# A graph and linear-attention layer with routed experts: queries and root products move to the first stage, compact denominators

**Trace summary.** How to read it: one execution, slowest core, us unless ns; L and a number is a source line. 1 busy time by engine, 2 the same in 40 slices (tenths; PEclk the granted TensorE clock), 3 DMA queues, 4 the chain that set the end, 5 groups by cost and what they waited for, 6 DMA issues and landing times.

```text
span 2858.2 us, 36540 instructions
## 1 busy us (share of the span) xinstructions
PE 2654.6 (93%) x11788; PEld 2110.7 (74%) x11788; DVE 1820.9 (64%) x3671; ACT 874.2 (31%) x1539; POOL 1052.8 (37%) x1003
## 2 busy tenths in 40 slices
PE   2788898989899999999988999999999799999999
PEld 2566666766688888888866777777777577777777
DVE  1678778788522223222258787888888577777775
ACT  1444444444222222222222232233232132323232
POOL 1688878888300000000025555555555301111110
PEclk7899999999899999999999999999999899999999
DMA  9777787777654444444466667776665622323231
GB/s 370 239 214 228 218 257 195 198 218 203 201 202 177 177 177 182 191 186 177 178 258 207 216 224 241 236 241 217 217 214 174 244 89 89 133 88 132 88 132 44
DMA packets 160027, 548.13 MB, mean 192 GB/s; under 512 B 26184, under 2 KB 67528, under 8 KB 108768
## 3 DMA queue, kind: packets, MB, share of 16 engines
q1 hardware_dynamic: 77088, 400.26, 36.5%
q0 software_dynamic: 35840, 84.23, 14.3%
q10 hardware_dynamic: 47040, 62.92, 6.1%
HBM read 305.52 MB, written 241.83 MB: 192 GB/s over the span
## 4 chain that ended last, share of the span: by engine, by line
PE 45%; issue 29%; DMA 11%; POOL 7%; DVE 4%; ACT 2%; SPq 1%; POOLq 0%; ACTq 0%; DVEq 0%
PE bank L1128 37%; DMA agg_d<-O,eidx 9%; PE bank L1252 2%; DVE x2T_low L292 2%; PE bank L1299 1%; POOL agg_d L367 1%; POOL a_xn_rows_low L292 1%; PE bank L1154 1%; POOL G_low L292 1%; SPq L488 1%; DMA agg_d<-O 1%; POOL G L357 1%; PE bank L410 1%; PE bank L411 1%; POOL rs L653 1%
## 5 line engine op out<-in xcount | busy, mean ns | idle before, releaser
L357 POOL DMA_INDIRECT G<-y_d,esrc x80 | 85.2, 1065 | 904.3 <-issue 716.3
L1004 DVE RECIPROCAL pd<-bank 128x512 f32<-128x512 f32 x80 | 268.2, 3353 | 88.1 <-PE bank L1252 88.1
L367 POOL DMA_INDIRECT agg_d<-O,eidx x160 | 256.9, 1605 | 163.6 <-DMA agg_d<-O,eidx 105.9
L783 ACT ACTIVATE low<-bank,b1c 128x512 f32<-128x512 f32 x80 | 55.0, 688 | 531.8 <-PE bank L1128 523.7
L431 ACT COPY O<-bank 128x512 f32<-128x512 f32 x160 | 94.1, 588 | 399.6 <-PE bank L411 299.3
L292 DVE TENSOR_TENSOR hT_made_low<-low,hT_made_high 128x512 fp32r<-128x512 f32 x80 | 55.3, 691 | 233.5 <-ACT hT_made_high L789 233.5
L707 POOL TENSOR_SCALAR veps<-mv 128x1 f32<-128x1 f32 x80 | 25.1, 314 | 466.2 <-DVE mv L984 466.2
L1135 PE MATMUL bank<-ident,a_xn 128*128 128x128 f32 x320 | 57.0, 305 | 126.6 <-DVE a_xn L896 126.6
L1128 PE MATMUL bank<-xnT_high,Wq_high 128*128 128x512 f32 x320 | 157.5, 492 | 7.7 <-DMA xnT_low<-xnT_low_d 6.4
L292 POOL TENSOR_TENSOR G_low<-G,G_high_mix 128x512 fp32r<-128x512 f32 x80 | 131.2, 1640 | 81.2 <-ACT G_high_mix L424 81.2
L292 POOL TENSOR_TENSOR a_xn_rows_low<-a_xn,a_xn_rows_high 128x512 fp32r<-128x512 f32 x80 | 140.1, 1752 | 56.7 <-ACT a_xn_rows_high L735 56.7
(11 more groups left out here) (199 smaller groups left out, 8175.1 us busy)
## 6 DMA issues: line engine op xcount, KB each, us to landing
xnT_high<-xnT_high_d SPq DMA_DIRECT2D x40, 1024.0 KB, 8.8
xnT_low<-xnT_low_d SPq DMA_DIRECT2D x40, 1024.0 KB, 10.3
agg_d<-O SPq DMA_DIRECT2D x20, 1040.0 KB, 19.3
b_agg<-agg_d SPq DMA_DIRECT2D x20, 1040.0 KB, 6.8
a_x<-in_x SPq DMA_DIRECT2D x20, 1024.0 KB
xnT_high_d<-xnT_high ACTq DMA_DIRECT2D x20, 1024.0 KB
xnT_low_d<-xnT_low ACTq DMA_DIRECT2D x20, 1024.0 KB
agg_d<-zero ACTq DMA_DIRECT2D x20, 1024.0 KB
```

The costliest lines, as they stand in the source:

```text
L357: pool.indirect_dma_start(G[:, j, :], None, table, bass.IndirectOffsetOnAxis(ap=esrc[:, b, j:j + 1], axis=0)).then_inc(e_g[j], 16)
L367: pool.indirect_dma_start(agg, bass.IndirectOffsetOnAxis(ap=eidx[:, j, 0:1], axis=0), O[:, j, 0:width], None, compute_op=ALU.add).then_inc ...
L783: act.activation(low[:, o, :], bank[2 + o % 2][:, :], ACT.Tanh, bias=b1c[:, o:o + 1]).then_inc(b_th, 1)
L1004: dve.reciprocal(pd[:, :], bank[2][:, :]).then_inc(m_z, 1)
```

**Timings so far.**

| | before |
|---|---|
| median of three runs | 2856.57 us |
| the profiled execution, its time and its span | 2860.02 us, 2858.2 us |
| granted TensorE clock, mean | 0.969 |
| PE, DVE, ACT, POOL busy | 93%, 64%, 31%, 37% |
| instructions | 36540 |
| DMA moved | 548.13 MB, mean 192 GB/s |

**Computes.**

```python
def sage(x, src, dst, W_l, W_r, b):
    summed = segment_sum(x[src], dst)
    deg = segment_sum(ones, dst)
    return (summed / maximum(deg, 1)[:, None]) @ W_l.T + x @ W_r.T + b
xn = layernorm(x)
h = tanh(sage(xn, src, dst, W1_l, W1_r, b1))          # first round of edges
gnn = sage(h, src, dst, W2_l, W2_r, b2)               # second round of edges
q_phi = elu(q @ proj) + 1; k_phi = elu(k @ proj) + 1   # 8 heads of 64
kv = einsum('nhf,nhd->hfd', k_phi, v)
z = 1.0 / einsum('nhf,hf->nh', q_phi, k_phi.sum(0))
mix = (einsum('nhf,hfd,nh->nhd', q_phi, kv, z)) @ w_proj + b_proj
x = x + gnn + mix
return x + experts(layernorm(x))                      # one of 8 experts for each row
```

**Patch.** The first stage, now `nodes`, makes keys, query features and the root product (x W1_r) from the same transposed rows, and stores the last two in place of the transposed rows. `hidden` adds the stored root product on VectorE. `mix` reads query features, makes the denominators once a group in a compact form (48 rows), takes their reciprocal there, and spreads it with one matmul a tile. The key sums leave TensorE for additions on GpSimd. In `mix`, GpSimd's order becomes scatter, low half, gather, and the bias additions come one step later. Steps in the first stage lag up to seven behind the first one. The places of buffers and several loads move along.

```diff
+        LAG = ({"gather": 2, "stats": 4, "norm": 5, "build": 5, "high": 5, "sum": 6, "scatter": 7},
+               {"gather": 0, "build": 2, "high": 2, "sum": 3, "scatter": 4})
...
+                if active(t, 7, NT):
+                    turn7, k7 = lagged(turn, k, 7)
+                    b7, j7 = k7 // 4, k7 % 4
+                    for phase, buf, done in ((q_d, qbuf, a_qphi), (r_d, rbuf, a_re)):
+                        sp.wait_ge(done, t - 6)
+                        sp.dma_start(phase[2 * turn7 + b7].rearrange("p (c n) -> p c n", c=KC)[:, j7, :],
+                                     buf[:, 0, j7, :]).then_inc(a_qr[j7], 16)
+                if active(g, 0, NG) and j == 0 and not (isinstance(g, int) and g < 2):
...
+            def hid_in(turn, b):
+                g = 2 * turn + b
+                sp.dma_start(flat(rin, b), r_d[g]).then_inc(b_rin[b], 16)
+                sp.dma_start(bagg[:, b].rearrange("p j w -> p (j w)"), agg1_g[g]).then_inc(b_agg[b], 16)
...
+                if active(t, 4, NT):
+                    rows = 128 if not (isinstance(t, int) and t - 4 >= NT - TG) else (N - (NP - GROUP)) // TG
+                    pool.wait_ge(a_phi, t - 3)
+                    need(pool, a_ks, t - 4)
+                    pool.tensor_tensor(acc[0:rows, :], acc[0:rows, :], low[0:rows, k % 4, :], ALU.add
+                                       ).then_inc(a_ks, 1)
...
-            def step(turn, k):
+            def mix(turn, k):
                 t = 8 * turn + k
-                edge_gather(pool, 1, turn, k, y_d.ap())
                 edge_scatter(pool, 1, turn, k, agg2_d.ap(), D)
                 edge_low(pool, 1, turn, k)
-                if active(t, 7, NT):
-                    turn1, kk = lagged(turn, k, 7)
+                edge_gather(pool, 1, turn, k, y_d.ap())
+                if active(t, 8, NT):
+                    turn1, kk = lagged(turn, k, 8)
                     b, j = kk // 4, kk % 4
                     if j == 0:
                         pool.wait_ge(m_x[b], 16 * (turn1 + 1))
                     xr = mx_[:, b, j, :]
                     pool.tensor_tensor(xr, xr, bias[:, :], ALU.add).then_inc(m_xb, 1)
-            turns(pool, step, 7)
...
+                if active(t, 6, NT):
+                    turn6, k6 = lagged(turn, k, 6)
+                    qr = qbuf[:, 0, k6 % 4, :]
+                    act.wait_ge(a_qp, t - 5)
+                    need(act, a_qr[k6 % 4], 32 * (2 * turn6 + k6 // 4))
+                    act.activation(qr, bank[6][:, :], ACT.Relu, scale=-1.0).then_inc(a_qmin, 1)
+                    act.wait_ge(a_qmin, t - 5)
+                    act.activation(qr, qr, ACT.Exp, scale=-1.0).then_inc(a_qexp, 1)
...
+                if active(t, 6, NT):
+                    turn6, k6 = lagged(turn, k, 6)
+                    act.wait_ge(a_rp, t - 5)
+                    need(act, a_qr[k6 % 4], 32 * (2 * turn6 + k6 // 4))
+                    act.copy(rbuf[:, 0, k6 % 4, :], bank[4][:, :]).then_inc(a_re, 1)
...
+                    if o == 0:
+                        dve.wait_ge(b_rin[b], 16 * (turn + 1))
+                    dve.wait_ge(b_h, 4 * g + o + 1)
+                    dve.tensor_tensor(low[:, o, :], bank[2 + o % 2][:, :], rin[:, b, o, :], ALU.add
+                                      ).then_inc(b_hs, 1)
+                    if o >= 1:
+                        low_of(o - 1)
+                low_of(KC - 1)
...
+                if active(t, 3, NT):
+                    turn3, kk = lagged(turn, k, 3)
+                    dve.wait_ge(m_zb, t - 2)
+                    dve.tensor_tensor(low[:, kk % 4, :], phq[kk // 4][:, 0, kk % 4, :], bank[kk % 2][:, :],
+                                      ALU.mult).then_inc(m_qz, 1)
+                edge_build(dve, 1, turn, k)
+                if active(t, 0, NT) and k % 4 == 0:
+                    g = 2 * turn + k // 4
+                    dve.wait_ge(m_den, g + 1)
+                    need(dve, m_zl, g)
+                    dve.reciprocal(pd[0:STACK, :], bank[2][0:STACK, :]).then_inc(m_z, 1)
...
+            def nodes(turn, k):
+                t = 8 * turn + k
+                if active(t, 6, NT):
+                    turn6, k6 = lagged(turn, k, 6)
+                    b6, j6 = k6 // 4, k6 % 4
+                    cols6 = slice(j6 * P, (j6 + 1) * P)
+                    if j6 == 0:
+                        pe.wait_ge(a_tl, 4 * (2 * turn6 + b6 + 1))
+                    need(pe, a_qphi, t - 6)
+                    product(bank[6][:, :], lambda n, c: Wq[n][:, 0, c, cols6],
+                            lambda n, c: xT[n][:, b6, c, :]).then_inc(a_qp, 1)
+                if item(0, turn, k, "sum"):
+                    need(pe, a_tl, t - 2 if not isinstance(t, int) else min(t - 2, NT))
+                edge_pe(pe, 0, turn, k, bank[5][:, :])
                 if active(t, 3, NT):
-                    turn3, kk = lagged(turn, k, 3)
-                    first = isinstance(t, int) and t == 3
-                    final = isinstance(t, int) and t == NT + 2
-                    pe.wait_ge(a_xl, t - 2)
-                    pe.wait_ge(a_pl, t - 2)
+                    turn3, k3 = lagged(turn, k, 3)
+                    b3, j3 = k3 // 4, k3 % 4
+                    pe.wait_ge(a_tl, t - 2)
+                    need(pe, a_phi, t - 3)
+                    product(bank[7][:, :], lambda n, c: xT[n][:, b3, c, j3 * P:(j3 + 1) * P],
...
+                            lambda n, c: Wk[n][:, 0, c, :]).then_inc(a_kp, 1)
+                if active(t, 2, NT):
+                    turn2, k2 = lagged(turn, k, 2)
+                    pe.wait_ge(a_xn, t - 1)
+                    need(pe, a_tl, t - 2)
+                    need(pe, e_o, t - 5)
+                    turn_tile(bank[5], ax[:, k2 // 4, k2 % 4, :]).then_inc(a_tr, 1)
+                if active(t, 6, NT):
+                    if isinstance(t, int) and t == 6:
+                        pe.wait_ge(s_split, 4)
+                    need(pe, a_re, t - 6)
+                    product(bank[4][:, :], lambda n, c: W1r[n][:, 0, c, cols6],
+                            lambda n, c: xT[n][:, b6, c, :]).then_inc(a_rp, 1)
+                if active(t, 5, NT):
+                    k5 = (k - 5) % 8
+                    pe.wait_ge(a_pl, t - 4)
+                    pe.wait_ge(a_xl, t - 4)
+                    first = isinstance(t, int) and t == 5
+                    final = isinstance(t, int) and t == NT + 4
                     for c in range(KC):
                         for i, (l, r) in enumerate(THREE):
-                            pe.matmul(bank[c][:, :], axr[l][:, 0, kk % 4, c * P:(c + 1) * P],
...
-                                      aph[r][:, 0, kk % 4, :], start=first and i == 0,
-                                      stop=final and i == 2, skip_group_check=True)
-                    cols = slice(2, 4) if isinstance(t, int) and t - 3 >= NT - TG else slice(0, 2)
-                    for n in range(2):
-                        last = pe.matmul(bank[4][0:2, :], valid[:, cols],
-                                         aph[n][:, 0, kk % 4, :], start=first and n == 0,
-                                         stop=final and n == 1, skip_group_check=True)
+                            last = pe.matmul(bank[c][:, :], axr[l][:, 0, k5 % 4, c * P:(c + 1) * P],
+                                             aph[r][:, k5 % 2, :], start=first and i == 0,
+                                             stop=final and i == 2, skip_group_check=True)
                     last.then_inc(a_T, 1)
-                if active(t, 0, NT):
-                    pe.wait_ge(a_tl, t + 1)
-                    need(pe, a_phi, t)
-                    product(bank[6][:, :], lambda n, c: xT[n][:, b, c, j * P:(j + 1) * P],
-                            lambda n, c: Wk[n][:, 0, c, :]).then_inc(a_kp, 1)
-            turns(pe, keys, 3, last=1)
+            turns(pe, nodes, 6, head=5)
...
-                                lambda n, c: xT[n][:, b, c, :], stop=False)
+                        need(pe, b_hs, 4 * g + o - 1)
                         if o == 0:
                             pe.wait_ge(b_al, 4 * (g + 1))
-                        product(ph, lambda n, c: W1l[n][:, 0, c, o * P:(o + 1) * P],
-                                lambda n, c: baT[n][:, 0, c, :], start=False).then_inc(b_h, 1)
-            group_turns(pe, hidden, 1)
-            pe.wait_ge(s_wq, 32)
-            pe.wait_ge(b_th, 4 * NG)
-            pe.wait_ge(b_yo, 4 * NG)
+                        product(bank[2 + o % 2][:, :], lambda n, c: W1l[n][:, 0, c, o * P:(o + 1) * P],
+                                lambda n, c: baT[n][:, 0, c, :]).then_inc(b_h, 1)
+            group_turns(pe, hidden, 1, head=2)
...
             def mix(turn, k):
                 t, b, j = 8 * turn + k, k // 4, k % 4
-                if active(t, 0, NT):
-                    if j == 0:
-                        pe.wait_ge(m_xt[b], 32 * (turn + 1))
-                    need(pe, m_phi, t - 1)
```

(216 more changed lines are left out.)

890 lines of the change are left out of this document (395 added, 495 removed).

**Outcome.** New time over old: 0.9758, so faster.

The changed kernel takes 2787.06 us, the median of four runs (2785.66 to 2789.18), against 2857.82 us before: a ratio of 0.9758, 95% interval 0.9746 to 0.977, or 71 us less. 2862 us was forecast.

A forecast was written before the change was run, and what follows sets the result against it. It took TensorE to bound the old third stage, with scatters filling slack in the first, and scatters to set the changed third stage's step. +280 - 205 - 70, about nothing, plus a few microseconds gave 2862 us, range 2785 to 2925.

The forecast's parts named there:

- TensorE sets `mix` and has slack in the first stage: Third stage: TensorE never free, 9.56 us a step; first stage: TensorE busy 587 us in 674, waiting scatters filling the rest.
- The first stage gains 24 matmuls a tile and becomes 11.8 us a step, +275 to 285 us: First stage: 50 matmuls and transposes take 11.8 us a tile, 945 us for 80 tiles against about 670, scatters hidden.
- `hidden` falls to 23.5 us a group, -205 us: Second stage: 96 matmuls in place of 144 cut a group from 34 us to 23.5, giving back 205 us.
- In `mix`, scatters that wait for one another set the step, at 8.5 us, so that only 70 us come back: Third stage: scatters average 8.5 us a step though TensorE needs 7.05; some 750 us against 820, 70 us gained.
- VectorE's reciprocal was not on the path, so its removal brings nothing: Third stage: VectorE's 3.35 us reciprocal was not on the path; no gain was counted for it.
- A denser start and denser changes of stage cost a few microseconds: Start and stage changes: becoming denser, they were put on the slow side at a few microseconds.
- The way to the other side: Third stage: lighter VectorE and loads let scatters land sooner, 7.5 us a step, giving 150 us and 2780 us in total.

**Why the prediction was wrong.**

The forecast was no change to speak of, 2862 us with a range from 2785; the kernel took 2787 us, inside the edge of the range but 71 us faster than before where +4 was forecast.

- **TensorE sets `mix` and has slack in the first stage: right.** Before, a step of `mix` (the stage of the second round of edges) was 9.56 us of gapless matmuls, and the first stage had 580 us of TensorE in 664. That the scatters fill this slack, as the prediction had it, is not borne out: with the gather moved behind the scatter in the old first stage, GpSimd waited for scatters 44.7 us in place of 63.3, and yet the kernel took 2865.22 us, 9 us more.
- **The first stage gains 24 matmuls a tile and becomes 11.8 us a step, +275 to 285 us: right.** It is 11.87 us, and the stage is 270 us longer (664 to 934 us).
- **`hidden` falls to 23.5 us a group, -205 us: right.** It is 23.5 us, and the stage, which makes h, is 199 us shorter (677 to 478 us). Both sums go by the spacing of starts, 0.228 us a matmul, and held within 1%, where the 0.39 us shown for one matmul would not have. The Trainium skill ("Perfetto Trace Analysis", section "Tensor Engine Instruction (MATMUL, LD_WEIGHTS)") warns that the shown end of a matmul is estimated and not observed.
- **In `mix`, scatters that wait for one another set the step, at 8.5 us, so that only 70 us come back: this step failed.** The step is 7.72 us, a scatter waits for the one before it 3 times in 400 us, and the stage gives 133 us. The 8.5 us was an estimate from two scatters of the old kernel that started 9.5 and 9.9 us after the one before. They tell little of a scatter's own time: TensorE held every step there to 9.56 us, they had waited only 0.8 and 1.1 us for the last scatter, and from 1560 to 2200 us the old kernel waited so 10 times in 67, 12.0 us in all. And in the old kernel the gather of the same step stood directly ahead of the scatter; the change turned that order round, and the prediction did not use it, though the diff shows it. With the old order alone put back in the changed kernel, the median time from a scatter's start to its landing rises from 5.0 to 7.4 us, the step to 8.45 us, and the time by 44 us to 2831.52 us. That this step is nearly the forecast 8.5 us is in part luck, as the estimate was not made from such a kernel.
- **VectorE's reciprocal was not on the path, so its removal brings nothing: right before, wrong after.** A VectorE that takes the reciprocal at full width in the changed kernel costs 217 us (3003.89 us, 10.62 us a step). In that run GpSimd waits for ScalarE and ScalarE for VectorE in each step, so the 3.35 us lie in a loop over these engines, through the output addition, the query halves and the gathered rows' halves. Without them the loop would take 7.3 us, by an estimate (10.62 less 3.35).
- **A denser start and denser changes of stage cost a few microseconds: wrong in sign.** Together they gave 10 us: the folding of weights between first and second stage is 19 us shorter (40 to 21 us); what follows `mix` is 9 us longer.
- **The way to the other side, scatters that land sooner, at 7.5 us a step and 2780 us:** this is nearly what happened (7.72 us, 2787 us), but its reason, a lighter VectorE and fewer loads, is not what the runs show. With VectorE made heavier by the full-width reciprocal the scatters still land after 4.9 us, and with 2 MB of loads a group less the changed kernel gains only 4 us. The order of gather and scatter did move the landing.

**The main cause of the 71 us:** matmuls moved from two stages that TensorE filled into one where it had slack, and the stage that lost them, `mix`, could use most of what it was freed of. The first stage took in 22 matmuls a tile (24 less the two of the key sums), 401 us for 80 tiles by the 0.228 us spacing, and grew by only 270 us; TensorE now has no idle time in its 934 us. With the folding and `hidden` this makes +270 - 19 - 199 = +52 us. `mix` turns that into a gain, -133 us, because its step falls from 9.56 to 7.72 us. That needs three things at once: fewer matmuls there (7.07 us a step), the compact reciprocal, one for four tiles (217 us worse without it), and scatters that stay off the path (44 us worse with the gather ahead of the scatter on GpSimd). What each stage took is read from the traces; the last two are shown by runs. Had the step fallen to 7.07 us, 80 steps would have given some 199 us, by the same estimate.

What stays open: how the order of gather and scatter makes a scatter late. With the gather put ahead, the 26 scatters of 52 that had a load of 1 or 2 MB issued close to them landed after 8.1 to 11.9 us and the others after 4.7 to 6.7 us, also where the gather stood directly ahead; so the order seems to work by moving scatters into the loads, but no run separates the two. That a burst makes scatters late was tested for one burst: with ScalarE's two casts swapped the changed kernel took 2836.97 us, with scatters of 11 us behind 2 MB of loads; without these loads it took 2787.56 us, 49 us less, and in the stretch without them no scatter took more than 8.9 us. That is still not the 2740 to 2770 us expected of it. The other transfers were not taken away one by one. What held the old first stage is open too.

**What to carry to other kernels.**

When work moves from a stage that one engine fills to one with slack, price both the slack and what limits the emptied stage next; there, read the loop over all engines, since an operation that was hidden under a long step (a 3.35 us reciprocal) can be the whole loss in a short one. A link of a serial chain of indirect transfers has no fixed time (4.7 to 11.9 us here): look at which large transfers are issued just before and after each, and compare the order of instructions in the diff. Do not take a link's time from a stage that another engine paces. A wait that looks like loss may space transfers apart; taking it away made this kernel 50 us slower.

**What was not expected of the hardware.**

- An accumulating scatter of a 128 x 512 tile landed 5.0 us (median) after the start of its instruction in the changed kernel. With the gather put ahead of it the median was 7.4 us, made of two kinds: 8.1 to 11.9 us with 1 or 2 MB of plain loads issued close to it, and 4.7 to 6.7 us without. The Trainium skill ("DMA: Bandwidth & Descriptors", section "SWDGE vs HWDGE vs iDMA") says that GpSimd's transfers have one queue only, and that each DMA engine takes turns between it and the others. That a burst in the other queue makes a scatter later agrees with this. A neighbour in the one queue shows little: 5.2 to 6.7 us with a gather less than 2 us ahead and no load close.
- VectorE's reciprocal takes as long for 40 rows (changed kernel) as for 128 (old kernel): 3.35 us in both. The gain of the compact form is that it is needed once for four tiles, not that it is narrow:

```profile
1825.03 3.35 DVE L1025 RECIPROCAL pd<-bank 40x512 f32<-40x512 f32 x1
```
